# Where the routed experts' weights are loaded and split, in an attention and mixture-of-experts kernel

**Profile.** How to read it: one execution, slowest core, us unless ns; L and a number is a source line. 1 busy time by engine, 2 the same in 40 slices (tenths; PEclk the granted TensorE clock), 3 DMA queues, 4 the chain that set the end, 5 groups by cost and what they waited for, 6 DMA issues and landing times.

```text
span 1189.4 us, 26402 instructions
## 1 busy us (share of the span) xinstructions
PE 996.0 (84%) x8634; PEld 523.1 (44%) x8634; DVE 861.3 (72%) x1790; ACT 653.5 (55%) x1219; POOL 581.1 (49%) x529
## 2 busy tenths in 40 slices
PE   2877515998989898999998989898989898999775
PEld 1444302444434444544444445444444454444433
DVE  5888787888877767687877776767676767687443
ACT  4777500554545566557676754666666555666341
POOL 6333207777660565446665743565656524644000
PEclk9888755999989999999999999999999899999889
DMA  5998826223242435354544444544454426344702
GB/s 167 275 293 279 248 70 205 68 72 90 73 119 63 97 66 111 58 107 82 103 86 99 89 78 74 98 85 92 73 105 77 104 37 118 56 72 68 154 3 35
DMA packets 99484, 126.41 MB, mean 106 GB/s; under 512 B 24873, under 2 KB 83514, under 8 KB 98834
## 3 DMA queue, kind: packets, MB, share of 16 engines
q0 software_dynamic: 41632, 60.79, 28.4%
q1 hardware_dynamic: 57730, 63.99, 18.1%
HBM read 71.63 MB, written 57.80 MB: 109 GB/s over the span
## 4 chain that ended last, share of the span: by engine, by line
PE 56%; DVE 12%; issue 8%; DMA 4%; ACT 3%; SPq 1%; POOL 0%; ACTq 0%; DVEq 0%
PE gup L1227 12%; PE pvp L1155 11%; PE outs L1254 9%; DVE part L1320 7%; PE smp L1111 6%; PE turn L1239 5%; PE stp L1136 4%; PE outs L1162 4%; PE turn L1202 2%; DMA rb<-rsum_d 2%; PE smp L1094 1%; DVE sg L1372 1%; ACT XC L1507 1%; DMA rsum_d<-recs 1%; DVE hf L1377 1%
## 5 line engine op out<-in xcount | busy, mean ns | idle before, releaser
L1490 ACT ACTIVATE probs<-stp 128x1024 f32<-128x1024 f32 (+1 forms) x320 | 300.1, 938 | 283.7 <-PE stp L1136 278.9
L1320 DVE TENSOR_REDUCE part<-smp 128x2 f32<-128x256 f32 (+2 forms) x372 | 345.8, 951 | 44.3 <-PE smp L1094 27.1
L1227 PE MATMUL gup<-gu_w,XC 128*128 (+1 forms) x1248 | 226.0, 318 | 13.8 <-DVE hf L1377 11.6
L954 POOL DMA_INDIRECT XG<-xrow_d,slots x144 | 146.6, 1018 | 82.7 <-issue 40.5
L961 POOL DMA_INDIRECT out<-Y,slots x72 | 118.5, 1645 | 133.7 <-ACT Y L1523 99.5
L1254 PE MATMUL outs<-dn_w,h 88*128 (+1 forms) x1248 | 181.7, 278 | 0.1
L961 POOL DMA_INDIRECT acc_d<-Y,slots x72 | 115.1, 1598 | 117.0 <-ACT Y L1523 101.8
L1155 PE MATMUL pvp<-probs,Vs 128*32 128x512 f32 (+3 forms) x1536 | 165.7, 504 | 2.0 <-DVE probs L1418 1.7
L1372 DVE SCALAR_TENSOR_TENSOR sg<-th,gup 128x176 f32<-128x176 f32 x208 | 69.9, 336 | 126.9 <-ACT th L1496 122.5
L1227 PEld LDWEIGHTS gup<-gu_w,XC 128*128 128x128 f16 x1248 | 114.5, 98 | 82.9 <-issue 29.2
L1111 PE MATMUL smp<-Ks,Qs 48*128 48x128 f16 (+2 forms) x744 | 112.7, 341 | 43.1 <-DVE part L1320 25.1
(11 more groups left out here) (172 smaller groups left out, 1113.1 us busy)
## 6 DMA issues: line engine op xcount, KB each, us to landing
rb<-rsum_d SPq DMA_DIRECT2D x60, 128.0 KB
Ks<-k_d SPq DMA_DIRECT2D x96, 64.0 KB
Qs<-q_d SPq DMA_DIRECT2D x96, 64.0 KB
v_d<-V SPq DMA_DIRECT2D x8, 544.0 KB, 4.6
Vs<-v_d SPq DMA_DIRECT2D x16, 272.0 KB, 3.1
acc_d<-YA SPq DMA_DIRECT2D x1, 4224.0 KB
X<-L_attn_x POOLq DMA_DIRECT2D x8, 512.0 KB, 5.0
xrow_d<-XR SPq DMA_DIRECT2D x8, 512.0 KB, 4.9
```

What stands on the lines that cost most here:

```text
L954: pool.indirect_dma_start(XG[:, q].rearrange("p a c t -> p (a c t)"), None, s.xrow_d, bass.IndirectOffsetOnAxis(ap=slots[:, r, 0:1], axis= ...
L1227: last = pe.matmul(gup[:, 0:2 * I], XC[:, x % 2, a, h], weights_of(s.gu_w, e, b, h, slice(0, 2 * I)), start=n == 0, stop=n == 5)
L1320: last = dve.tensor_reduce(part[:, g % 2, k0 // CH, :, j, t], banks[:, :, col:col + w], AX.X, ALU.max)
L1490: act.activation(to, of, ACT.Exp, scale=float(DK) ** -0.5 / QS ** 2).then_inc(exp_done, 1)
```

**Timings so far.**

- Median of three runs: 1192.81 us (1188.93 to 1199.66)
- Profiled execution: time, span: 1191.05 us, 1189.4 us
- Granted TensorE clock, mean over the span: 0.939
- Busy share PE, DVE, ACT, POOL: 84%, 72%, 55%, 49%
- DMA: 126.41 MB, mean 106 GB/s

**Computes.**

```python
xn = _layernorm(x)                          # x: 4 x 1024 x 256, float32
x = x + attention(xn, Wq, bq, ..., Wo, bo)  # 16 heads of 16, causal
      + moe(xn, gate_w, w_gate, w_up, w_down, sw_gate, sw_up, sw_down)
def moe(x):
    scores = softmax(x @ gate_w.T)          # 16 experts
    topk_w, topk_idx = top_k(scores, 4)     # weights divided by their sum
    # w_gate, w_up: 16 x 256 x 176, w_down: 16 x 176 x 256
    y = sum over the 4 experts of topk_w * (silu(x @ w_gate[e]) * (x @ w_up[e])) @ w_down[e]
    return y + silu(x @ sw_gate) * (x @ sw_up) @ sw_down   # shared experts, width 352
```

**Change tried.** The 16 routed experts are no longer loaded and split in `prepare`, which keeps the two shared experts. SyncE now loads them in the third stage, through two staging areas laid over the ring of gathered rows `XG` and over the sum buffer `YA`; ScalarE and VectorE split one expert per three slots, from slot 2, the gate and up part first and the down part two slots later. GpSimd starts gathering rows into `XG` when all are split. The columns of the last eight shared tiles go to `XG` as its buffers come free, instead of to `XC`, and the late shared sums, which stood in `XG`, go to `YA`.

```diff
@@ prepare @@
-                for n in range(EPC):
-                    e = c * EPC + n
-                    pool.wait_ge(lo_made, 2 * (c * EPC + n + 1))
-                    load_expert(n, *(w[bass.ds(e, 1)].rearrange("o r c -> (o r) c") for w in (s.w_gate, s.w_up, s.w_down)))
...
-                weights_high(c, 0)
                 product(c, 2)
...
-                weights_high(c, 1)
...
-                weights_low(c, 0)
                 low_half(c, 2)
                 low_half(c, 3)
                 values(c, 0)
                 values(c, 1)
-                weights_low(c, 1)
@@ attention_and_experts @@
-        YS = XG[:, :, :, :, :].rearrange("p g a c t -> p (g a c t)").bitcast(F32).rearrange("p (t d) -> p t d", t=KT)
+        stage = [XG[:, :, :, :, :].rearrange("p g a c t -> p (g a c t)").bitcast(F32),
+                 YA[:, :, :].rearrange("p t d -> p (t d)")]
...
+        WEIGHTS_FROM, WEIGHTS_STEP = 2, 3
...
+        def weights_at(g, n, half):
+            k = g * SLOTS + n - WEIGHTS_FROM - 2 * half
+            return k // WEIGHTS_STEP if k >= 0 and k % WEIGHTS_STEP == 0 and k // WEIGHTS_STEP < E else None
...
+            pool.wait_ge(wlo_done, 2 * E)
             for r in range(GB):
                 gather(r)
...
+            def load_weights(e):
+                if e >= 2:
+                    sp.wait_ge(wlo_done, 2 * (e - 1))
+                elif e == 1:
+                    sp.wait_ge(added[0], 16)
+                    sp.wait_ge(cleared, 32)
+                for a, w in enumerate((s.w_gate, s.w_up)):
+                    sp.dma_start(gu_stage[e % 2][:, :, a, :], w[e].rearrange("(c p) i -> p c i", p=P)).then_inc(we_in[e % 2], 16)
+                sp.dma_start(dn_stage[e % 2], s.w_down[e].rearrange("(c p) n -> p c n", p=IP)).then_inc(we_in[e % 2], 16)
...
+            def late_columns(t):
+                sp.wait_ge(xp_done, UT - GB + t - ST + 1)
+                sp.dma_start(XG[:, t - ST].rearrange("p a c t -> p (a c t)"), s.xcol_d[t]).then_inc(late_in[t - ST], 16)
...
+            load_weights(0)
             send_max(0)
...
+                    e = weights_at(g, n, 0)
+                    if e is not None and e + 1 < E:
+                        load_weights(e + 1)
...
@@ gate_up, on TensorE @@
+                        if x < ST:
+                            pe.wait_ge(xc_in[x % 2], 16 * (x // 2 + 1))
+                        else:
+                            pe.wait_ge(late_in[x - ST], 16)
+                    columns = XC[:, x % 2] if x < ST else XG[:, x - ST]
...
+                    if x == 0:
+                        pe.wait_ge(wlo_done, 2 * E)
...
@@ VectorE @@
-                    dve.wait_ge(xp_done, UT)
-                    dve.tensor_scalar(YS[:, t - ST], yp, 1.0 / (HS * WS), None, ALU.mult).then_inc(yo_done, 1)
+                    if (t - ST) % (KT // 2) == 0:
+                        dve.wait_ge(added[0], 16 * (adds_before_half(B - 2, (t - ST) // (KT // 2)) + 1))
+                    dve.tensor_scalar(YA[:, t - ST], yp, 1.0 / (HS * WS), None, ALU.mult).then_inc(yo_done, 1)
...
+            def weights_low(e, part):
+                dve.wait_ge(whi_done, 2 * e + part + 1)
+                of, to = ((gu_stage[e % 2], s.gu_w[:, e].rearrange("p b c (a i) -> p b c a i", a=2)),
+                          (dn_stage[e % 2], s.dn_w[:, e]))[part]
+                dve.scalar_tensor_tensor(out=to[:, 1], in0=of, scalar=WS, in1=to[:, 0], op0=ALU.mult,
+                                         op1=ALU.subtract).then_inc(wlo_done, 1)
...
+                    for half in range(2):
+                        if weights_at(g, n - 1, half) is not None:
+                            weights_low(weights_at(g, n - 1, half), half)
@@ ScalarE, at the end of a slot @@
+            def weights_high(e, part):
+                if part == 0:
+                    act.wait_ge(we_in[e % 2], 48 * (e // 2 + 1))
+                of, to = ((gu_stage[e % 2], s.gu_w[:, e].rearrange("p b c (a i) -> p b c a i", a=2)),
+                          (dn_stage[e % 2], s.dn_w[:, e]))[part]
+                act.activation(to[:, 0], of, ACT.Copy, scale=WS).then_inc(whi_done, 1)
...
+                    for half in range(2):
+                        if weights_at(g, n, half) is not None:
+                            weights_high(weights_at(g, n, half), half)
```

More of the change, by code:

```diff
@@ L156, in prepare @@
     MO = D // P
-    EPC = E // NCH
-    assert EPC == SH == 2 and NCH % 2 == 0 and NCH >= 6 and s.QC == 2 and s.HG == 2 * MO
+    assert SH == 2 and NCH % 2 == 0 and NCH >= 6 and s.QC == 2 and s.HG == 2 * MO
     with ExitStack() as ctx:
@@ L167, in prepare @@
         bvb = sb("bvb", [P, D])
-        gu = sb("gu_stage", [P, EPC, HC, 2, I])
-        dn = sb("dn_stage", [IP, EPC, 2, D])
+        gu = sb("gu_stage", [P, SH, HC, 2, I])
+        dn = sb("dn_stage", [IP, SH, 2, D])
         X = sb("X", [P, 2, TPC, D])
@@ L192, in prepare @@
         const_set = sem("const_set"); const_made = sem("const_made"); wo_clear = sem("wo_clear"); wo_in = sem("wo_in")
-        gu_in = [sem(f"gu_in{i}") for i in range(EPC)]; hi_made = sem("hi_made"); lo_made = sem("lo_made")
+        gu_in = [sem(f"gu_in{i}") for i in range(SH)]; hi_made = sem("hi_made"); lo_made = sem("lo_made")
         w_in = sem("w_in"); w_scaled = sem("w_scaled"); b_in = sem("b_in"); w_hi = sem("w_hi"); w_lo = sem("w_lo"); v_ones = sem("v_ones"); k_ones = sem("k_ones"); half_made = sem("half_made"); b_scaled = sem("b_scaled")
@@ L340, in one, with expert_parts @@
             return t.rearrange("p o c n -> p (o c) n")
-        def expert_parts(c, n):
-            e = slice(E + n, E + n + 1) if c is None else bass.ds(c * EPC + n, 1)
+        def expert_parts(n):
+            e = slice(E + n, E + n + 1)
             return ([one(s.gu_w[:, e, a]).rearrange("p c (a i) -> p c a i", a=2) for a in range(2)],
@@ L371, in columns, with weights_high @@
                                    ACT.Copy).then_inc(xt_done, 1)
[L373 to L376, removed]
+            def weights_high(n):
+                (gh, _), (dh, _) = expert_parts(n)
+                act.wait_ge(gu_in[n], 48)
                 act.activation(gh, gu[:, n], ACT.Copy, scale=WS).then_inc(hi_made, 1)
@@ L425, in _ @@
             for n in range(SH):
-                weights_high(None, n)
+                weights_high(n)
             over_steps(act, step)
@@ L481, in values, with weights_low @@
                         op0=ALU.mult, op1=ALU.add).then_inc(v_out, 1)
[L483 to L486, removed]
+            def weights_low(n):
+                (gh, gl), (dh, dl) = expert_parts(n)
+                dve.wait_ge(hi_made, 2 * n + 1)
                 dve.scalar_tensor_tensor(out=gl, in0=gu[:, n], scalar=WS, in1=gh,
                                          op0=ALU.mult, op1=ALU.subtract).then_inc(lo_made, 1)
-                dve.wait_ge(hi_made, 2 * done + 2)
+                dve.wait_ge(hi_made, 2 * n + 2)
                 dve.scalar_tensor_tensor(out=dl, in0=dn[:, n], scalar=WS, in1=dh,
@@ L525, in _ @@
             for n in range(SH):
-                weights_low(None, n)
+                weights_low(n)
             over_steps(dve, step)
@@ L811, in attention_and_experts @@
         last_tiles = [stp[:, 0, 0:D], stp[:, 1, 0:D], gup[:, 0:D], turn[:, 0:D]]
-        YS = XG[:, :, :, :, :].rearrange("p g a c t -> p (g a c t)").bitcast(F32).rearrange("p (t d) -> p t d", t=KT)
+        stage = [XG[:, :, :, :, :].rearrange("p g a c t -> p (g a c t)").bitcast(F32),
+                 YA[:, :, :].rearrange("p t d -> p (t d)")]
+        GUW = HC * 2 * I
+        gu_stage = [t[:, 0:GUW].rearrange("p (c a i) -> p c a i", c=HC, a=2) for t in stage]
+        dn_stage = [t[0:IP, GUW:GUW + 2 * D].rearrange("p (c n) -> p c n", c=2) for t in stage]
+        WEIGHTS_FROM, WEIGHTS_STEP = 2, 3
         SLOTS = 20
@@ L925, in attention_and_experts @@
         sel_made = sem("sel_made"); floored = sem("floored"); inverted = sem("inverted"); spread = sem("spread")
+        late_in = [sem(f"late_in{i}") for i in range(GB)]
+        we_in = [sem("we_in0"), sem("we_in1")]; whi_done = sem("whi_done"); wlo_done = sem("wlo_done")
         xp_done = sem("xp_done"); xc_done = sem("xc_done"); gu_done = sem("gu_done"); th_done = sem("th_done")
@@ L1021, in spread_reciprocals @@
                                  s.rsum_d[g % 2, h:h + 1, :].broadcast_to([32, N])).then_inc(rb_in, 16)
+            def load_weights(e):
[7 more added lines that the diff above has]
+                sp.dma_start(dn_stage[e % 2], s.w_down[e].rearrange("(c p) n -> p c n", p=IP)).then_inc(we_in[e % 2], 16)
             def shared_columns(t):
                 if t >= 2:
-                    sp.wait_ge(gu_done, SH * (t - 1) if t < ST else SU + UT - 1 + t - ST if t < ST + 2 else
-                               SH * (t - 1) + UT)
+                    sp.wait_ge(gu_done, SH * (t - 1))
                 sp.dma_start(XC[:, t % 2].rearrange("p a c t -> p (a c t)"), s.xcol_d[t]).then_inc(xc_in[t % 2], 16)
```

(24 more changed lines are left out.)

**Outcome.** Change in run time: +0.76%.

| | before | after |
|---|---|---|
| Median, 12 runs of each kernel | 1192.17 us | 1201.84 us |
| Range | 1187.6 to 1199.66 | 1191.95 to 1205.92 |
| Ratio, 95% interval | | 1.0076 (1.0048 to 1.0103) |
| Profiled execution: time, span | 1191.05, 1189.4 | 1197.33, 1195.6 |
| First exponential of the third stage | 204.59 | 197.32 |

The account below looks back on a forecast made before the run. The prediction took a loop of VectorE, TensorE and ScalarE to bound the preparation, and VectorE and TensorE to be busy in slots 2 to 50. It summed 1193 - 15 (preparation) + 8 (slots) = 1186 us, between 1170 and 1200.

Parts of the forecast that it names:

- The loads fit beside 95 GB/s: Third stage, slots 2 to 50: the moved weight loads fit beside the 95 GB/s of traffic there; no time was added.
- 8 us for VectorE's 25 us: Slots 2 to 50: VectorE's waits absorb most of the added 0.5 us a slot; 0.17 us a slot lost, 8 us.
- 1.5 us off each of eight chunks: Preparation: without the experts' remainders VectorE reaches TensorE's low rows sooner, saving 1.5 us on each of eight chunks.
- 3 us off the tail: End of the preparation: 3 us saved there, part of the 15 us in all.
- The late columns move nothing: Last eight shared tiles: loading their columns to the gathered-row ring changes the time by nothing.
- a way to a slower kernel: Preparation, held by TensorE's round trip, returns only 6 us; VectorE passes on 18 of 25 us: 1205 us; slower given 0.18.

**Why the prediction missed.**

The forecast was 1186 us: 15 us saved in the preparation, 8 us lost where the splits now lie, nothing for the loads. The medians moved the other way, from 1192.17 to 1201.84 us.

The main cause: the loads and splits cost 17.5 us where they now lie, in the first 60 slots of the attention (196.8 us; with neither loaded nor split it was 179.3), while up to the first exponential of that stage the kernel gained only 7.3 us. In the cost, loading alone makes 8.7 us, VectorE's remainders 7.3 us with loads and high parts in place, ScalarE's high parts 1.5 us, which is within the scatter of single traces. On the whole kernel, with the loads left out and the splits kept the ratio was 1.0022 (0.9995 to 1.0049), against 1.0076 (1.0048 to 1.0103) with both.

- "The loads fit beside 95 GB/s": this step failed, and most weighs on the result. It compared bytes with bytes and put the loads at nothing; alone they cost 8.7 us. Their volume did fit, and in the first group of 20 slots they cost nothing (57.9 us against 57.7). What they hit is the latency of small transfers on the same queue. From the second group on, VectorE needs the reciprocals of the group before, which go through a store and a broadcast on SyncE's queue. Three loads stood ahead of the store in program order. The trip grew from 8.1 to 11.5 us, VectorE stood 2.96 us, and in the run with loads alone 3.9 us, with TensorE 4.7 us behind it. In the third group TensorE stood 1.9 us for the columns of a shared tile, issued right behind an expert's loads, and two slots took 3.6 us more; with the loads left out they took what they had taken before.
- "8 us for VectorE's 25 us": with splits alone 7.3 us, so the size came out, and of the 20.3 us that they added to VectorE's busy time its waits took in the larger part, as forecast. (Of the 126.9 us that the forecast read as waits for the tanh, the profile puts 122.5 down to it.) The picture behind it holds for the first group: 7 us more work, 2.7 us longer. What it left out is TensorE's clock. In the second group the remainders held up VectorE's reductions, TensorE stood 1.15 and 0.80 us for VectorE, and the clock fell to 1.2 GHz from 279 to 292 us. It fell there with the splits alone too, where VectorE did not wait for the broadcast, and in the changed kernel it fell 1.1 us before that wait began. So the splits brought the clock down, and the wait for the broadcast came on top: slots 26 to 28 took 10.2 us with neither loads nor splits, 12.4 with the splits alone, 16.7 with both. That the term's size was right is in part luck, as the fallen clock was not in it. With the loads alone it was the other way round: TensorE stood 4.72 us in one piece behind the broadcast and its clock fell inside that piece; the three slots took 16.3 us. The Trainium skill, "TensorE: Matmul & The Clock Gate", section "HAM oscillation — how this bites in real kernels", describes a TensorE that waits for a DMA, finds its clock down after the wait and does the next work at half rate. The trace of the loads alone agrees, with 0.50 granted from 306 to 310 us; the fall in the changed kernel, behind two short waits for VectorE, is not that pattern.
- "1.5 us off each of eight chunks": mis-sized. The cause was right, the wait for the low rows fell from about 3.0 to 1.9 us, but TensorE's value products, 3.0 to 4.5 us in the chunks before, 3.7 in the mean, took 4.2 to 4.4 us in every chunk but the last, as the low stretch of the clock moved onto them. TensorE ended the chunks 5.5 us earlier, not 12.
- "3 us off the tail": 0.8 us of it. The last remainder lay beside the last store of the values; the next stage began 3.6 us after the last values, before 4.4 us.
- "The late columns move nothing": in the trace they took away a wait of 1.8 us for columns in the last group, hidden in a total that put most of TensorE's idle time down to VectorE, and four slots became 3.3 us shorter. In four other kernels with the same part the four slots became only about 1 us shorter. As a total it can't be measured: that part alone gave 0.9994 (0.9963 to 1.0025).
- The prediction also named a way to a slower kernel, with 6 us back from the preparation and 18 us passed on by a VectorE that is 0.95 busy. It came closer than the forecast: 7.3 and 16.5 us in the traces. But that is in part luck: VectorE was 0.79 to 0.88 busy in the three groups, and half of the loss was the loads, which this way did not have.

With the same work at other slots, away from the reciprocals' trip, the ratio was 1.0050 (1.0025 to 1.0075) and the 60 slots took 191.8 us, so 5 us of the loss hang on the place. What stays open: why the second group still lost 6 us there, and how much of the trip's growth is SyncE's order and how much the loads' data ahead in the transfers. No run had the loads issued after the broadcast. The profiled execution accounts for 6.2 of the 9.7 us between the medians; over the timed runs the mean granted clock was 0.933 after, and 0.935 and 0.937 in two sets of runs of the kernel before, which goes the same way, but no trace shows where.

**What to carry to other kernels.**

Before moving bulk loads beside a busy stage, look for the small transfers in it that an engine waits for, and ask what will stand ahead of them in the issuing engine's program and in its queue; free bandwidth says nothing about that. Price moved work by the stretch where it lands and by the slots in which the engines meet there, and count that idle pieces of TensorE can cost twice, once as idle time and once as a fallen clock. Ahead of a stage border, check which store is still landing: work beside it can be nearly free, as here, where removing 1.5 us of it gave 0.8 us.

**What the hardware showed beyond that.**

- The granted clock fell though TensorE never stood long: in the changed kernel its longest idle piece between 270 us and the fall at 278.8 us was 1.15 us, and from 274 to 278 us it was busy 2.85 us of 4.
- In the runs with memsets, one GpSimd memset of 128 x 22528 and one of 88 x 16384 float16 elements (18.9 and 13.9 us) held VectorE: four of its `tensor_scalar` instructions on 128 x 256 elements, about 0.41 us each elsewhere, spanned 33.79 us.

```profile
17.55 33.79 DVE L453 TENSOR_SCALAR XN<-X,mv,rfin 128x256 f32<-128x256 f32 x4
18.46 18.90 POOL L324 MEMSET gu_w<- 128x22528 f16 x1
37.30 13.89 POOL L325 MEMSET dn_w<- 88x16384 f16 x1
```

The Trainium skill, "SBUF — State Buffer", section "SBUF: two separate sides", says that GpSimd and some VectorE operations take one pair of ports by an exclusive lock for a whole instruction, and the other fully blocks. The trace agrees: VectorE went on when the second memset ended, at 51.2 us.
